# Two graph convolution layers: multiply by the weight behind the gathers instead of ahead of them

**Trace summary.** One profiled execution on the slowest core, in us unless ns is written; L12 is line 12 of the kernel. 1 busy time (PEld: TensorE's weight loads), 2 busy tenths in 40 slices (PEclk: granted clock), 3 DMA queues, 4 the chain that ended last, 5 costly groups with the idle time before them and its releaser, 6 DMA issues. The chain is left out here.

```text
span 4107.5 us, 64396 instructions
## 1 busy us (share of the span) xinstructions
PE 3125.8 (76%) x11718; PEld 2148.7 (52%) x11718; DVE 2241.2 (55%) x7662; ACT 892.4 (22%) x2583; POOL 2748.3 (67%) x2879
## 2 busy tenths in 40 slices
PE   6999948877788774895888877888877666767763
PEld 4444426655666652343677666677544444444442
DVE  6500047666666656445888858677654433443435
ACT  2333300000200000441444456555310000100000
POOL 4777767777677775335777767777137777477774
PEclk9999969899899986998777769777898887788876
DMA  4433323333333334676555546555123333333332
GB/s 145 152 147 146 144 77 105 106 106 105 96 106 106 106 108 129 257 293 233 164 164 164 164 137 174 161 163 162 42 63 105 105 106 105 99 105 106 105 105 91
DMA packets 226898, 540.02 MB, mean 131 GB/s; under 512 B 73482, under 2 KB 107948, under 8 KB 212876
## 3 DMA queue, kind: packets, MB, share of 16 engines
q0 software_dynamic: 136528, 374.97, 30.7%
q1 hardware_dynamic: 57880, 103.46, 7.0%
q10 hardware_dynamic: 32164, 57.91, 4.8%
HBM read 390.04 MB, written 146.09 MB: 131 GB/s over the span
## 5 line engine op out<-in xcount | busy, mean ns | idle before, releaser
L634 POOL DMA_INDIRECT gcn_edges_g<-table,rows_i x782 | 740.5, 947 | 426.4 <-ACTq L905 188.8
L953 PE MATMUL ps<-gcn_edges_g,gcn_edges_onehot 128*128 x1760 | 619.2, 491 | 315.6 <-SPq L650 281.0
L999 DVE TENSOR_TENSOR acc<-acc,ps 128x256 f32 (+1 forms) x880 | 369.2, 420 | 734.2 <-PE ps L953 724.9
L953 PEld LDWEIGHTS ps<-gcn_edges_g,gcn_edges_onehot 128*128 128x128 f32 x1760 | 386.3, 239 | 540.3 <-issue 489.1
L313 POOL DMA_INDIRECT records<-rec,slots x391 | 381.6, 976 | 167.7 <-issue 124.0
L634 POOL DMA_INDIRECT score_g<-table8v,rows_i x391 | 379.2, 970 | 133.8 <-issue 110.9
L634 POOL DMA_INDIRECT rel_g<-table,rows_i x391 | 371.4, 950 | 132.3 <-issue 98.1
L634 POOL DMA_INDIRECT score_g<-table8k,rows_i x391 | 372.8, 954 | 128.7 <-issue 112.1
L634 POOL DMA_INDIRECT conv_edges_g<-table,rows_i x391 | 370.6, 948 | 127.4 <-issue 95.0
L365 PE MATMUL ps<-w,xt 128*128 128x512 f32 x1000 | 435.8, 595 | 18.0 <-ACT xt L335 18.0
L1078 PE MATMUL ps<-q,onehot_t 128*128 x880 | 319.1, 498 | 109.8 <-DVE onehot_t L1177 87.7
(11 more groups left out here) (323 smaller groups left out, 4781.8 us busy)
## 6 DMA issues: line engine op xcount, KB each, us to landing
table<-tb SPq DMA_DIRECT2D x50, 1280.0 KB, 4.6
score_dst_bc<-dst_rows ACTq DMA_DIRECT2D x110, 256.0 KB, 3.6
sum_dst_bc<-dst_rows ACTq DMA_DIRECT2D x110, 256.0 KB, 3.5
gcn_edges_g<-table,rows_i POOLq DMA_INDIRECT x782, 2.7
table<-gcn_tb SPq DMA_DIRECT2D x50, 128.0 KB, 1.7
records<-rec,slots POOLq DMA_INDIRECT x391
rel_g<-table,rows_i POOLq DMA_INDIRECT x391, 2.8
conv_edges_g<-table,rows_i POOLq DMA_INDIRECT x391, 2.8
```

The costliest lines, as they stand in the source:

```text
L634: pool.indirect_dma_start(out=m.g[:, 2 * slot_of(p) + j, 0:D], out_offset=None, in_=table, in_offset=bass.IndirectOffsetOnAxis(ap=m.rows_i ...
L953: mm = pe.matmul(bank(m, i % BANKS, 0, width), m.onehot[:, 2 * k + j, :], window(m.g, slot + j, 0, width), start=(j == 0), stop=(j == 1))
L999: nc.vector.tensor_tensor(acc, acc, bank(m, i % BANKS, 0, width), ALU.add).then_inc(added, 1)
```

**Timings so far.**

| | us |
|---|---|
| three runs | 4113.00, 4113.14, 4117.08 (median 4113.14) |
| profiled execution | 4109.31 |
| its span on the core | 4107.5 |
| POOL busy | 2748.3 (67%) |
| PE busy | 3125.8 (76%) |
| DVE busy | 2241.2 (55%) |
| ACT busy | 892.4 (22%) |

**Computes.**

```python
def _L1_gnn_ref(x, W, M, edge_src, edge_dst):
    self_term = x @ W
    msg = x @ M
    agg = jax.ops.segment_sum(msg[edge_src], edge_dst, num_segments=x.shape[0])
    return jax.nn.relu(self_term + agg)
...
def _L3_gnn_ref(x, edge_index, W, b, resW, resb):
    ...                       # edges plus one loop per node
    norm = dis[src] * ew * dis[dst]
    for l in range(W.shape[0]):          # two layers
        x_res = x
        h = x @ W[l]
        msg = norm[:, None] * h[src]
        agg = jax.ops.segment_sum(msg, dst, num_segments=N) + b[l]
        x = jax.nn.relu(agg + x_res @ resW + resb)
    return x
```

**Patch.** In the two layers of the fourth graph layer the gathers now fetch `x*dis`, not `(x @ W)*dis`; the sums are transposed and multiplied by W behind the edge stage (`SumProduct`), in `hidden_nodes` for the first weight and in `last_nodes` for the second. `attention_output` and `hidden_nodes` only scale rows (on ACT, with the maximum folded in in the second) and store them. The kept transposes `m.xt` are gone there, so the residual product `x @ resW` makes its own inside the edge stages (`TurnedTerm`: two transposes, an ACT copy, the product, one tile every 8 items). Both weights are loaded at the start of `attention_output`. The second layer's own term is added to `m.acc` inside `conv_edges`, and some zeroing goes from DVE to ACT.

```diff
+            nc.vector.memset(m.zero[:, :], 0.0)
...
 class SelfTerm:
...
-    def vector(self, dve, i):
+    def vector(self, dve, i, added):
         t = self.tile(i - 1)
         if t is not None:
             m, nc = self.m, self.nc
             dve.wait_ge(self.product, t + 1)
-            if self.bias is None:
-                nc.vector.tensor_copy(m.q[:, t, :], bank(m, self.BANK, 0, D)).then_inc(self.kept, 1)
-            else:
-                nc.vector.tensor_tensor(m.q[:, t, :], self.bias, bank(m, self.BANK, 0, D), ALU.add).then_inc(self.kept, 1)
+            dve.wait_ge(added, i - 1 + UNROLL)
+            nc.vector.tensor_tensor(m.acc[:, t, 0:D], m.acc[:, t, 0:D], bank(m, self.BANK, 0, D),
+                                    ALU.add).then_inc(self.kept, 1)
+            dve.wait_ge(self.kept, t + 1)
...
+class TurnedTerm:
+
+
+    EVERY, TURN, MULTIPLY, KEEP = 8, 2, 5, 7
...
+    def tensor(self, pe, i):
+        t = self.tile(i, self.TURN)
+        if t is not None:
+            if t >= 2:
+                pe.wait_ge(self.xt_ready, t - 1)
+            for k in (0, 1):
+                mm = pe.transpose(bank(self.m, 4 + t % 2, k * P, (k + 1) * P), self.source[:, t, k * P:(k + 1) * P],
+                                  self.m.ident[:, :])
+            mm.then_inc(self.turned, 1)
+        t = self.tile(i, self.MULTIPLY)
+        if t is not None:
+            if t == 0:
+                pe.wait_ge(self.weights_in, 16)
+            pe.wait_ge(self.xt_ready, t + 1)
+            if t >= 2:
+                pe.wait_ge(self.kept, t - 1)
+            for k in (0, 1):
+                mm = pe.matmul(bank(self.m, 6 + t % 2, 0, D), self.xt[:, t % 2, k, :], self.w[:, k, :],
+                               start=(k == 0), stop=(k == 1))
+            mm.then_inc(self.product, 1)
+
+    def scalar(self, act):
+        for t in range(NT):
+            act.wait_ge(self.turned, t + 1)
+            if t >= 2:
+                act.wait_ge(self.product, t - 1)
+            self.nc.scalar.activation(self.xt[:, t % 2, :, :], bank(self.m, 4 + t % 2, 0, D)
+                                      .rearrange("p (k n) -> p k n", k=2), self.func).then_inc(self.xt_ready, 1)
+
+    def vector(self, dve, i, added):
+        t = self.tile(i, self.KEEP)
+        if t is not None:
+            dve.wait_ge(self.product, t + 1)
+            self.nc.vector.tensor_tensor(self.m.q[:, t, :], self.bias, bank(self.m, 6 + t % 2, 0, D),
+                                         ALU.add).then_inc(self.kept, 1)
...
+        self_term = SelfTerm(ctx, nc, m, stage, own) if own is not None else None
+        if turned is not None:
+            self_term = TurnedTerm(ctx, nc, m, stage, *turned)
...
+class SumProduct:
+
+
+    SLOTS, TURNS, PRODUCTS = 4, (0, 1, 2), (3, 4, 5)
...
+    def turn(self, pe, t):
+        if 0 <= t < NT:
+            if t >= 3:
+                pe.wait_ge(self.xt_ready, t - 2)
+            for k in (0, 1):
+                mm = pe.transpose(bank(self.m, self.TURNS[t % 3], k * P, (k + 1) * P),
+                                  self.m.acc[:, t, k * P:(k + 1) * P], self.m.ident[:, :])
+            mm.then_inc(self.turned, 1)
+
+    def keep_turned(self, act, t):
+        if 0 <= t < NT:
+            act.wait_ge(self.turned, t + 1)
+            if t >= self.SLOTS:
+                act.wait_ge(self.product, t - self.SLOTS + 1)
+            self.nc.scalar.activation(self.xt[:, t % self.SLOTS, :, :], bank(self.m, self.TURNS[t % 3], 0, D)
+                                      .rearrange("p (k n) -> p k n", k=2), ACT.Copy).then_inc(self.xt_ready, 1)
+
+    def multiply(self, pe, t):
+        if 0 <= t < NT:
+            pe.wait_ge(self.xt_ready, t + 1)
+            if t >= 3:
+                pe.wait_ge(self.joined, t - 2)
+            for k in (0, 1):
+                mm = pe.matmul(bank(self.m, self.PRODUCTS[t % 3], 0, D), self.xt[:, t % self.SLOTS, k, :], self.w[:, k, :],
+                               start=(k == 0), stop=(k == 1))
+            mm.then_inc(self.product, 1)
+
+    def tensor(self, pe):
+        for i in range(NT + 2):
+            self.turn(pe, i)
+            self.multiply(pe, i - 2)
+
+    def join(self, dve, t, out):
+        if 0 <= t < NT:
+            dve.wait_ge(self.product, t + 1)
+            self.nc.vector.scalar_tensor_tensor(out[:, t, 0:D], bank(self.m, self.PRODUCTS[t % 3], 0, D),
+                                                self.m.dis[:, t:t + 1], self.m.q[:, t, :], ALU.mult,
+                                                ALU.add).then_inc(self.joined, 1)
...
 def first_layer_nodes(nc, m, a):
...
+                t = i - 7
+                if 0 <= t < NT and t % 2:
+                    act.wait_ge(norm.normed, t + 1)
+                    nc.scalar.activation(m.acc[:, t, :], m.zero[:, :].to_broadcast([P, ACCW]), ACT.Copy)
...
-                if 0 <= t < NT:
+                if 0 <= t < NT and t % 2 == 0:
...
+def store_rows(sp, m, t, ready, stored):
+    sp.wait_ge(ready, t + 1)
+    sp.dma_start(m.table1[t * P:(t + 1) * P, :], m.acc[:, t, 0:D]).then_inc(stored, 16)
...
 def hidden_nodes(nc, m, a, h):
...
-        rows = Projection(ctx, nc, m, "gcn1", a.w3[1], m.table1, m.dis, (0, 1, 2), (3, 4, 5))
...
-            for i in range(NT + 1):
-                rows.turn(pe, i, h, cut)
-                rows.multiply(pe, i - 1)
+            pe.wait_ge(m.gcn_w_in, 32)
+            sums.tensor(pe)
...
-            for i in range(NT + 2):
-                rows.keep_turned(act, i)
-                rows.to_rows(act, i - 2, kept)
+            for i in range(NT + 3):
+                sums.keep_turned(act, i)
+                t = i - 3
+                if 0 <= t < NT:
+                    act.wait_ge(sums.joined, t + 1)
+                    nc.scalar.activation(m.acc[:, t, 0:D], h[:, t, :], ACT.Relu, scale=m.dis[:, t:t + 1]).then_inc(scaled, 1)
...
-            for i in range(NT + 4):
-                if i < NT:
-                    nc.vector.scalar_tensor_tensor(h[:, i, :], m.acc[:, i, 0:D], m.dis[:, i:i + 1], m.q[:, i, :], ALU.mult,
-                                                   ALU.add).then_inc(summed, 1)
-                if 1 <= i <= NT:
-                    dve.wait_ge(summed, i)
-                    nc.vector.tensor_scalar(h[:, i - 1, :], h[:, i - 1, :], 0.0, None, ALU.max).then_inc(cut, 1)
-                t = i - 4
-                if 0 <= t < NT:
-                    dve.wait_ge(rows.tb_ready, t + 1)
-                    nc.vector.tensor_copy(m.acc[:, t, 0:D], rows.tb[:, t % rows.SLOTS, :]).then_inc(kept, 1)
+            for t in range(NT):
+                sums.join(dve, t, h)
...
 def last_nodes(nc, m, h, out):
...
+        sums = SumProduct(ctx, nc, m, "gcn1", m.gcn_w[:, 1, :, :])
...
-            for t in range(NT):
-                norm.root(act, t)
+            for i in range(NT + 4):
+                sums.keep_turned(act, i)
+                norm.root(act, i - 4)
...
                 norm.vector(dve, i - 1, h)
                 if 1 <= i <= NT:
-                    dve.wait_ge(joined, i)
+                    dve.wait_ge(sums.joined, i)
                     nc.vector.scalar_tensor_tensor(m.acc[:, i - 1, 0:D], m.acc[:, i - 1, 0:D], 0.0, m.x[:, i - 1, :], ALU.max,
                                                    ALU.add).then_inc(norm.summed, 1)
-                if i < NT:
-                    nc.vector.scalar_tensor_tensor(m.acc[:, i, 0:D], m.acc[:, i, 0:D], m.dis[:, i:i + 1], m.q[:, i, :],
-                                                   ALU.mult, ALU.add).then_inc(joined, 1)
+                sums.join(dve, i, m.acc)
...
 def attention_tables(nc, m, a):
...
-            for t in range(NT):
-                norm.root(act, t)
+            for i in range(NT + 3):
+                norm.root(act, i)
+                t = i - 3
+                if 0 <= t < NT:
+                    act.wait_ge(norm.normed, t + 1)
+                    copy(m.acc[:, t, :], m.zero[:, :].to_broadcast([P, ACCW]))
...
-            for i in range(NT + 7):
-                norm.vector(dve, i - 1, m.x)
-                t = i - 8
-                if 0 <= t < NT:
-                    dve.wait_ge(norm.normed, t + 1)
-                    nc.vector.memset(m.acc[:, t, :], 0.0)
-                if 1 <= i <= NT:
-                    dve.wait_ge(joined, i)
-                    nc.vector.scalar_tensor_tensor(m.acc[:, i - 1, 0:D], m.acc[:, i - 1, 0:D], 0.0, m.x[:, i - 1, :], ALU.max,
+            for i in range(NT + 6):
+                norm.vector(dve, i, m.x)
+                if i < NT:
+                    nc.vector.scalar_tensor_tensor(m.acc[:, i, 0:D], m.acc[:, i, 0:D], 0.0, m.x[:, i, :], ALU.max,
                                                    ALU.add).then_inc(norm.summed, 1)
-                if i < NT:
-                    nc.vector.tensor_tensor(m.acc[:, i, 0:D], m.acc[:, i, 0:D], m.q[:, i, :], ALU.add).then_inc(joined, 1)
             dve.wait_ge(norm.normed, NT)
-            for t in range(NT - 1, WINDOWS):
```

(38 more changed lines are left out.)

79 lines of the change are left out of this document (47 added, 32 removed).

**Predicted.** The prediction took POOL's gathers to bound the edge stages, PE attention_output, and DVE last_nodes and the start of attention_tables. Terms -26.0, -9.0, -0.5, 0, -1.5 and +3.3 sum to -33.7 us, from 4113.1 to 4079.4; range 4070 to 4091.

**Effect.** Faster: a run takes 0.89% less time than it did.

The changed kernel took 4076.93 us (median of five runs, 4076.21 to 4080.01), where the kernel before took 4115.96 beside it (median of five, 4113.0 to 4117.08): a ratio of 0.9911, 95% interval 0.9901 to 0.9922. The forecast was 4079.4 us, range 4070 to 4091, chance of faster 0.92. The profiled execution of the changed kernel took 4077.45 us, with a span of 4075.5; before it was 4109.31 with 4107.5.

The account below looks back on a forecast made before the run.

Parts of the forecast that it names:

- attention_output, -26.0 forecast: Main term: transposes and first weight's product leave PE's loop, so tiles take 3.66 us and the stage shortens by 26.0 us.
- The tail: End of attention_output, from last combine to last scaled rows: 4.4 us instead of 10.4, 6.0 less.
- The weights' loads: Start of attention_output: two loads ahead of the small ones in SP's queue cost 0.8 to 2.5 us, 1.5 taken.
- Both engines are full there: attention_output without the removed work: PE and DVE both full, making 3.66 us a tile the new pace.
- Rival 2: attention_output: hand-overs add 0.2 us a tile, 22 tiles lose 4.4, total 4083.8; chance inside the forecast's 0.76.
- attention_tables, -9 forecast: DVE loses q's addition and the zeroing; POOL paces scatters at 1.26 us, 7.5 less, first tile 2.0 earlier; -9 taken.
- first_layer_nodes and the edge stages: Zeroing moved to ACT gives -0.5 in first_layer_nodes; work added to edge stages hides beside POOL's gathers, 0 us.
- hidden_nodes, -1.5 forecast: DVE's three steps a tile become one and PE starts at once: 31.2 us instead of 32.7, range -3 to +1.
- the first two tiles' products at half clock: Start of hidden_nodes: PE begins at half clock, which costs 2.1 us more.
- last_nodes, +3.3 forecast: Added transposes, copy and product hide behind DVE's 1.50 us a tile; only the start shows, +2.5 to +4.2.
- Rival 1: PE at half clock through all of last_nodes, 2.18 us a tile, 16.3 us on top, total 4095.7; chance 0.07.
- The rule of the Trainium skill: last_nodes: a PE idling briefly between matmul groups swings between clock levels, putting the term nearer 16.3 us on top.

Follow-up runs that it names:

- the second trace: The changed kernel itself, unaltered, run and profiled again on the chip of the other experiments: 4071.9 us beside 4109.1 for the kernel before, ratio 0.9910.
- the two last kernels: Changed kernel with idle PE products in edge stages and before attention_output: 4072.36 us; second also with weights' loads behind, last_nodes' last normalization step on ACT: 4068.67 us.

**Why the prediction was right, step by step.**

**attention_output, -26.0 forecast, -25.9 measured.** The pace was read from the trace of before where the removed work had not begun yet the earlier trace rows, and it held to the hundredth: 22 tiles took 80.2 us (80.5 forecast, 102.0 before), 21.9 less. The tail shrank by 5.99 (6.0 forecast). The weights' loads cost 0.95 by all traces, 1.1 in this one, inside the bounds of 0.8 to 2.5; the 1.5 that I took was too much. These three give -26.7; the rest of the difference, +0.8, is the stretch from the last gather to SP's first load, which the forecast has no term for and which ran from 12.5 to 16.6 us. So the mechanism is shown, but that the sum meets the forecast to 0.1 us is luck: with the same loop the gap was 119.6 to 124.0 over seven traces. "Both engines are full there" was nearly right: PE is, DVE has 0.08 us of air. Rival 2 (hand-overs over 3.66) is out.

**attention_tables, -9 forecast, -10.8 measured.** First tile 2.0 earlier (2.0 forecast), scatters 6.9 faster (7.5): together 8.9. The remaining 2.0 came in the 28 groups, where nothing was changed; these took 210.3 to 214.1 us where the stage in front of them was changed, and 214.5 and 213.7 in the two traces where it was not, so it can't be told from scatter and is not counted for the mechanism.

**first_layer_nodes and the edge stages.** -0.7 for -0.5. `gcn0_edges` and `gcn1_edges` +0.8 each in the profile, as much as the untouched `rel`; -0.1 and 0.0 in the second trace. `conv_edges` +1.4, and +0.9 in the second trace, inside the bounds of -1 and +2. (The forecast's 1.27 us per gather divides a window that has some 7 us of the stage's edges in it; from issue to issue it is 1.25, 488.0 us over 390.)

**hidden_nodes, -1.5 forecast, -2.8 measured, mis-sized in its range.** The step "the first two tiles' products at half clock" was one case of several: in the first trace they took 1.91 and 1.15 us, about 1.0 over full clock where the forecast had 2.1, and that is most of the 1.3 missed. The gap of the changed kernel and its versions was 39.6 to 43.4 us against 44.1, so -0.7 to -4.5, and the bound of -3 left the full-clock start out.

**last_nodes, +3.3 forecast, +5.1 measured, the term that was too small.** The bounds were +2.5 at full clock and +4.2 at half. At full clock the runs gave +2.7, and at half +5.1. The first join 3.26 us after the first transpose is the 3.3 forecast. Over the bound of 4.2 are the second join, 2.00 us behind the first where the forecast had 1.7, a start of PE 0.16 later than in a trace with full clock, and the 0.6 us behind the last join that an unchanged stage had, too. Its mechanism was as described: only the start shows, and DVE keeps 1.50 a tile. Rival 1, the half clock throughout, did not come. The rule of the Trainium skill that I set against it ("TensorE: Matmul & The Clock Gate", the section on psum-queue depth-cycling) would have PE swing between both levels under such short pauses; here, with 0.15 to 0.4 us of pause in a tile of 1.50, products stayed at 1.03 to 1.13. The likeness to the edge stages from which that rival had its weight was also a slip: it set 72%, PE's own work of 1.09 us in a tile, beside 68%, the busy time of the windows view; by the latter count PE was busy 18.16 of 20 us in the middle of `last_nodes`, 91%.

**The sum.** -33.7 forecast; the stretches outside the gather stages gave -35.9 and -40.4 in two traces, the medians -39.0 and -37.2. The errors of the terms are mostly below 2 us, one sign in `last_nodes` and the other in the tables and `hidden_nodes`. The median came only 2.5 us below the forecast in part by luck: the three runs of before that it started from lay low (median 4113.1; with two more 4116.0), which hid 2.8 of the 5.3 us by which the gain was larger than forecast.

**What to carry to other kernels.**

Look in the trace of before for a stretch in which the work to be removed has not started or has ended: its pace is the pace after the change, including the engine that is late next, and it is worth more than any sum of durations. Work that leaves the pacing engine of a node stage and enters a stage paced by something else is free if it fits, and here it fitted several times over. Terms that depend on the clock at a stage's start deserve both ends in the range, since the same code started warm in some executions and cold in others.

**What the runs showed of the chip that I had not expected.**

- More PE work raised the granted clock of a stage that POOL paces from 0.79 to 0.99, and nearly twice the passes cost no time (487.8 us against 488.9). With a product behind every item of both graph convolutions' edge stages, in the two last kernels, the clock was 0.99 in both, too, and the stages took 489.0 to 489.5 us.
- The clock at the start of a short stage varied between executions of the same code: `last_nodes` began with products of 1.91 us in one and of 1.13 in another, after pauses of 0.89 and 1.53 us; in the kernel with the weights' loads behind, a pause of 0.89 us was followed by products of 1.13. So the length of the pause does not decide it; what does is not shown here.
- The gathers' pace varied between executions of the same code: `rel` took either about 489.2 or about 490.2 us, and `conv_edges`, `gcn0_edges` and `gcn1_edges` went with it, some 4 us over the kernel, while a loop of `attention_output` repeated to 0.02 us in nine traces.
